# Edge gathers of a two-layer graph kernel: two tiles in 64 fetched row by row by SyncE and ScalarE, one of them half by GpSimd

### What does this kernel compute?

```python
# layer 0: relational
hr  = einsum('ni,rio->rno', x, weight)                 # 3 relations
h   = segment_sum(hr[edge_type, src] * edge_weight[:, None], dst)
x1  = layernorm(x + relu(h))
# layer 1: messages on edges, gated update of nodes
msg = silu(concat([x1[src], x1[dst], edge_attr]) @ W1 + b1) @ W2 + b2
agg = segment_sum(msg, dst) / clip(count, 1)
gate, tr = sigmoid(concat([x1, agg]) @ Wg + bg), tanh(concat([x1, agg]) @ Wt + bt)
out = layernorm(x1 + layernorm(gate * x1 + (1 - gate) * tr))
```

### Which lines change?

Two tiles in each body of 64 are no longer gathered whole, where it was one. In pass one SyncE fetches the 128 rows of the first of them, and ScalarE the second in two halves of 64 rows, one at step 0 and one at step 4 of the body, each behind that step's index loads. In pass two SyncE fetches the first tile in shares of 28, 28, 24, 24 and 24 rows at steps 3 to 7; ScalarE 64 rows of the second in the shares that it had before; GpSimd the other 64 rows with a gather of 64 rows, after the six whole gathers of the last step. ScalarE's index load in pass two stands ahead of its rows where it stood behind them. Semaphores of the rows go from two to four for each queue, and the lists of row numbers are twice as long.

```diff
-HAND_SP = P // 2
-SHARES = (12, 12, 12, 12, 8, 8)
+BY_HAND = 2
+SP_SHARES = (28, 28, 24, 24, 24)
+ACT_SHARES = (12, 12, 12, 12, 8, 8)
+ACT_ROWS = sum(ACT_SHARES)
-def tiles_of(i, s):
+def tiles_of(i, s, by_hand_too=0):
     if by_hand(i, s):
-        return GROUP - 1
+        return GROUP - BY_HAND + by_hand_too
...
 # by_row
-        eng.dma_start(to[r:r + 1, :], table[ds(row), :]).then_inc(done[r % 2], 16)
+        eng.dma_start(to[r:r + 1, :], table[ds(row), :]).then_inc(done[r % len(done)], 16)
...
 # pass one
-        GH = b.sb("GH", [P, P])
-        hand_src, hand_typ = b.sb("hand_src", [1, BODIES * P], I32), b.sb("hand_typ", [1, BODIES * P], I32)
-        hand_idx = b.sb("hand_idx", [1, BODIES * P], I32)
+        GH = b.sb("GH", [P, BY_HAND * P])
+        hand_src, hand_typ = (b.sb(f"hand_{n}", [1, BY_HAND * BODIES * P], I32) for n in ("src", "typ"))
+        hand_idx = hand_src
...
 # pass one, SyncE
-                for r in range(0, HAND_SP, 16):
-                    by_row(nc, sp, mybir.EngineType.SP, hr, hand_idx[0:1, ds(i * P + r, 16)], range(r, r + 16), GH, hand_sp)
+                for r in range(0, P, 16):
+                    by_row(nc, sp, mybir.EngineType.SP, hr, hand_idx[0:1, ds(2 * i * P + r, 16)], range(r, r + 16),
+                           GH[:, 0:P], hand_sp)
...
 # pass one, ScalarE
-                if s == 0 and i is not BODIES:
-                    wait_apart(act, hand_free, i + 1, passed)
-                    for r in range(HAND_SP, P, 16):
-                        by_row(nc, act, mybir.EngineType.Activation, hr, hand_idx[0:1, ds(i * P + r, 16)], range(r, r + 16), GH, hand_act)
+                if s % HALF == 0 and i is not BODIES:
+                    if m == 0:
+                        wait_apart(act, hand_free, i + 1, passed)
+                    for r in range(m * P // 2, (m + 1) * P // 2, 16):
+                        by_row(nc, act, mybir.EngineType.Activation, hr, hand_idx[0:1, ds((2 * i + 1) * P + r, 16)],
+                               range(r, r + 16), GH[:, P:2 * P], hand_act)
...
 # pass two, GpSimd
+            def gather_half(s):
+                col = (s % HALF) * GROUP + GROUP - 1
+                nc.gpsimd.indirect_dma_start(
+                    out=GH[0:P - ACT_ROWS, P:2 * P], out_offset=None, in_=hs,
+                    in_offset=bass.IndirectOffsetOnAxis(ap=meta_sb[s // HALF][0:P - ACT_ROWS, 0, col:col + 1], axis=0),
+                ).then_inc(gathered[s % RING], 16)
...
                 gather(s, tiles_of(i, s))
+                if by_hand(i, s):
+                    wait_apart(pool, hand_free, i + 1, passed)
+                    gather_half(s)
...
 # pass two, SyncE
-                if s >= STEPS - RING and i is not BODIES:
-                    if s == STEPS - RING:
+                late = s - STEPS + len(SP_SHARES)
+                if late >= 0 and i is not BODIES:
+                    if late == 0:
...
-                    n = HAND_SP // RING
-                    first = (s - STEPS + RING) * n
+                    first, n = sum(SP_SHARES[:late]), SP_SHARES[late]
...
 # pass two, ScalarE: ahead of its rows, where it was behind them
+                m = s // HALF
+                if s % HALF == 1 and not (i is BODIES and m == 1):
+                    load(2 * i + m + 1, 1 - m)
...
 # pass two, VectorE
-                    n = GE - P
-                    for part in range(2):
-                        dve.wait_ge(hand_sp[part], 8 * HAND_SP * (i + 1))
-                        dve.wait_ge(hand_act[part], 8 * (P - HAND_SP) * (i + 1))
+                    n = GE - BY_HAND * P
+                    for part in range(4):
+                        dve.wait_ge(hand_sp[part], 4 * P * (i + 1))
+                        dve.wait_ge(hand_act[part], 4 * ACT_ROWS * (i + 1))
```

More of the change, by code:

```diff
@@ L77, in by_hand, with landed @@
     return s == STEPS - 1 and i is not BODIES
-def tiles_of(i, s):
+def tiles_of(i, s, by_hand_too=0):
     if by_hand(i, s):
-        return GROUP - 1
+        return GROUP - BY_HAND + by_hand_too
     return LAST_TILES if is_last(i, s) else GROUP
-def landed(i, s):
-    per_body = STEPS // RING * GROUP - (1 if s % RING == RING - 1 else 0)
-    return 16 * (per_body * i + GROUP * (s // RING) + tiles_of(i, s))
+def landed(i, s, by_hand_too=0):
+    per_body = STEPS // RING * GROUP - (BY_HAND - by_hand_too if s % RING == RING - 1 else 0)
+    return 16 * (per_body * i + GROUP * (s // RING) + tiles_of(i, s, by_hand_too))
 def by_row(nc, eng, engine, table, idx, rows, to, done):
@@ L338, in phase_relational @@
         hand_loaded, hand_ready, hand_free = b.sem("hand_loaded"), b.sem("hand_ready"), b.sem("hand_free")
-        hand_sp = [b.sem(f"hand_sp{i}") for i in range(2)]
-        hand_act = [b.sem(f"hand_act{i}") for i in range(2)]
+        hand_sp = [b.sem(f"hand_sp{i}") for i in range(4)]
+        hand_act = [b.sem(f"hand_act{i}") for i in range(4)]
         passed = keep["passed"]
@@ L364, in _ @@
         def _(sp):
-            sp.dma_start(hand_src[:, :], hand[0:1, 0:BODIES * P]).then_inc(hand_loaded, 16)
-            sp.dma_start(hand_typ[:, :], hand[1:2, 0:BODIES * P]).then_inc(hand_loaded, 16)
+            sp.dma_start(hand_src[:, :], hand[0:1, 0:BY_HAND * BODIES * P]).then_inc(hand_loaded, 16)
+            sp.dma_start(hand_typ[:, :], hand[1:2, 0:BY_HAND * BODIES * P]).then_inc(hand_loaded, 16)
             for to, of in loads:
@@ L477, in aggregate @@
                 for u in range(GROUP):
-                    rows = GH[:, :] if by_hand(i, s) and u == GROUP - 1 else G[s % RING][:, u * P:(u + 1) * P]
+                    h = u - GROUP + BY_HAND
+                    rows = GH[:, h * P:(h + 1) * P] if by_hand(i, s) and h >= 0 else G[s % RING][:, u * P:(u + 1) * P]
                     last = nc.tensor.matmul(out, onehot[:, u * P:(u + 1) * P], rows, start=(u == 0), stop=(u == GROUP - 1))
@@ L487, in step @@
                 if by_hand(i, s):
-                    for n in range(2):
-                        pe.wait_ge(hand_sp[n], 8 * HAND_SP * (i + 1))
-                        pe.wait_ge(hand_act[n], 8 * (P - HAND_SP) * (i + 1))
+                    for n in range(4):
+                        pe.wait_ge(hand_sp[n], 4 * P * (i + 1))
+                        pe.wait_ge(hand_act[n], 4 * P * (i + 1))
                 pe.wait_ge(acc_free, g + 1)
@@ L719, in phase_messages @@
         G = [b.sb(f"mG{i}", [P, GE]) for i in range(RING)]
-        GH = b.sb("mGH", [P, P])
-        hand_rows = [b.sb(f"mhand_rows{i}", [1, P // 2], I32) for i in range(2)]
+        GH = b.sb("mGH", [P, BY_HAND * P])
+        hand_rows = [b.sb(f"mhand_rows{i}", [1, n], I32) for i, n in enumerate((P, ACT_ROWS))]
         pre = [b.sb(f"pre{i}", [P, GE]) for i in range(2)]
@@ L742, in phase_messages @@
         hand_loaded = [b.sem(f"mhand_loaded{i}") for i in range(2)]
-        hand_sp = [b.sem(f"mhand_sp{i}") for i in range(2)]
-        hand_act = [b.sem(f"mhand_act{i}") for i in range(2)]
+        hand_sp = [b.sem(f"mhand_sp{i}") for i in range(4)]
+        hand_act = [b.sem(f"mhand_act{i}") for i in range(4)]
         agg_done = b.sem("magg_done")
@@ L776, in _ @@
         def _(sp):
-            sp.dma_start(hand_rows[0][:, :], hand[0:1, 0:HAND_SP]).then_inc(hand_loaded[0], 16)
+            sp.dma_start(hand_rows[0][:, :], hand[0:1, 0:P]).then_inc(hand_loaded[0], 16)
             sp.wait_ge(w_zeroed, 1)
@@ L785, in step @@
                 sp.dma_start(dst_all[s % RING][:, :], dst_row[ds(g), :].to_broadcast([P, GE])).then_inc(dst_loaded[s % RING], 16)
-                if s >= STEPS - RING and i is not BODIES:
-                    if s == STEPS - RING:
+                late = s - STEPS + len(SP_SHARES)
+                if late >= 0 and i is not BODIES:
+                    if late == 0:
                         wait_apart(sp, hand_free, i + 1, passed)
                         wait_apart(sp, hand_loaded[0], 16 * (i + 1), passed)
-                    n = HAND_SP // RING
-                    first = (s - STEPS + RING) * n
-                    by_row(nc, sp, mybir.EngineType.SP, hs, hand_rows[0][0:1, first:first + n], range(first, first + n), GH, hand_sp)
+                    first, n = sum(SP_SHARES[:late]), SP_SHARES[late]
+                    by_row(nc, sp, mybir.EngineType.SP, hs, hand_rows[0][0:1, first:first + n], range(first, first + n),
+                           GH[:, 0:P], hand_sp)
                     if s == STEPS - 1:
-                        sp.dma_start(hand_rows[0][:, :], hand[0:1, ds((i + 1) * P, HAND_SP)]).then_inc(hand_loaded[0], 16)
+                        sp.dma_start(hand_rows[0][:, :], hand[0:1, ds(2 * (i + 1) * P, P)]).then_inc(hand_loaded[0], 16)
             in_bodies(sp, step)
@@ L806, in _ @@
             act.sem_inc(silu_done, 2)
-            act.dma_start(hand_rows[1][:, :], hand[0:1, HAND_SP:P]).then_inc(hand_loaded[1], 16)
+            act.dma_start(hand_rows[1][:, :], hand[0:1, 2 * P - ACT_ROWS:2 * P]).then_inc(hand_loaded[1], 16)
             act.wait_ge(a_ones, 2)
```

(14 more changed lines are left out.)

### What does the profiler show before the change?

One profiled execution on the slowest core, in us unless ns is written; L12 is line 12 of the kernel. 1 busy time (PEld: TensorE's weight loads), 2 busy tenths in 40 slices (PEclk: granted clock), 3 DMA queues, 4 the chain that ended last, 5 costly groups with the idle time before them and its releaser, 6 DMA issues. The chain is left out here.

```text
span 8248.4 us, 141604 instructions
## 1 busy us (share of the span) xinstructions
PE 4825.5 (59%) x27732; PEld 4455.7 (54%) x27733; DVE 3801.6 (46%) x8505; ACT 713.2 (9%) x853; POOL 6010.9 (73%) x6236
## 2 busy tenths in 40 slices
PE   5333444444444444444567777777777777777763
PEld 3333333444444444444566666666666767777762
DVE  3333333334444444444544444444444555555569
ACT  1000000000000000000211111111111111111125
POOL 4777777777777777777277777777777777777774
PEclk7555666665666666666788888888888899999986
DMA  4111111111111111111544444444444444444422
GB/s 163 56 56 55 56 55 55 56 56 55 56 55 56 55 55 56 55 56 55 161 137 134 137 134 135 136 134 135 136 135 135 135 135 135 135 135 135 135 88 65
DMA packets 429303, 806.55 MB, mean 98 GB/s; under 512 B 168150, under 2 KB 219350, under 8 KB 426870
## 3 DMA queue, kind: packets, MB, share of 16 engines
q0 software_dynamic: 196928, 403.70, 17.1%
q1 hardware_dynamic: 145558, 339.12, 11.9%
q10 hardware_dynamic: 86306, 59.40, 2.3%
HBM read 756.75 MB, written 44.96 MB: 97 GB/s over the span
## 5 line engine op out<-in xcount | busy, mean ns | idle before, releaser
L349 POOL DMA_INDIRECT G<-hr,idx x3077 | 2910.0, 946 | 989.3 <-issue 973.7
L760 POOL DMA_INDIRECT mG<-hs,mmeta_sb x3077 | 2903.5, 944 | 965.9 <-issue 926.5
L479 PE MATMUL ps<-G,S 128*128 128x128 f32 x6160 | 1317.4, 401 | 1803.3 <-DMA G<-hr,idx 1718.8
L479 PEld LDWEIGHTS ps<-G,S 128*128 128x128 f32 x6160 | 1241.3, 308 | 1871.2 <-issue 1014.2
L964 PE MATMUL ps<-Hd,ST 128*128 x6256 | 1062.7, 340 | 973.1 <-DVE ST L847 972.2
L964 PEld LDWEIGHTS ps<-Hd,ST 128*128 128x128 f32 x6256 | 975.7, 246 | 1127.9 <-issue 1127.7
L930 DVE TENSOR_TENSOR pre<-ps,mG 128x1024 f32<-128x1024 f32 (+1 forms) x391 | 472.0, 1207 | 1433.5 <-DMA mG<-hs,mmeta_sb 1290.9
L414 DVE TENSOR_SCALAR S<-ps,rel,w_sb 128x128 f32<-128x128 f32 x3128 | 1033.2, 404 | 14.3
L970 PE MATMUL ps<-A,mS 128*128 128x129 f32 x6256 | 823.3, 288 | 0.0
L970 PEld LDWEIGHTS ps<-A,mS 128*128 128x128 f32 x6256 | 800.6, 206 | 0.0
L958 PE MATMUL ps<-w1e_sb,ea 128*128 128x256 f32 x3128 | 741.5, 380 | 9.5 <-DMA ea<-in_edges 9.5
(11 more groups left out here) (120 smaller groups left out, 2733.6 us busy)
## 6 DMA issues: line engine op xcount, KB each, us to landing
dst_all<-in_dst_row SPq DMA_DIRECT2D x391, 512.0 KB
ea<-in_edges SPq DMA_DIRECT2D x391, 256.0 KB
G<-hr,idx POOLq DMA_INDIRECT x3077
mG<-hs,mmeta_sb POOLq DMA_INDIRECT x3077
GH<-hr SPq DMA_DIRECT2D x3072, 0.5 KB
GH<-hr ACTq DMA_DIRECT2D x3072, 0.5 KB
mGH<-hs ACTq DMA_DIRECT2D x3072, 0.5 KB
mGH<-hs SPq DMA_DIRECT2D x3072, 0.5 KB
```

The source lines that it names most:

```text
L349: nc.gpsimd.indirect_dma_start(out=G[s % RING][:, u * P:(u + 1) * P], out_offset=None, in_=hr, in_offset=bass.IndirectOffsetOnAxis(ap=idx[ ...
L479: last = nc.tensor.matmul(out, onehot[:, u * P:(u + 1) * P], rows, start=(u == 0), stop=(u == GROUP - 1))
L760: nc.gpsimd.indirect_dma_start(out=G[s % RING][:, u * P:(u + 1) * P], out_offset=None, in_=hs, in_offset=bass.IndirectOffsetOnAxis(ap=meta ...
```

### What were the times without the change?

| | |
|---|---|
| median of 3 runs | 8247.09 us (8244.54 to 8253.95) |
| profiled execution, its own time | 8250.59 us |
| its span in the trace | 8248.4 us |
| GpSimd busy | 6010.9 us (73%) |
| TensorE busy | 4825.5 us (59%) |
| VectorE busy | 3801.6 us (46%) |
| ScalarE busy | 713.2 us (9%) |
| 102 to 3890 us (pass one): GpSimd busy, granted clock, DMA share | 2862.93 us, 0.62, 0.20 |
| 4112 to 7880 us (pass two): GpSimd busy, granted clock, DMA share | 2847.61 us, 0.89, 0.42 |

### What was predicted before the run?

GpSimd's gathers were taken to bound both edge passes. From 8247 us, 60 less in pass one, 10 less in pass two and 6.5 more for index arithmetic gave about 8184 us, range 8166 to 8204.

### What happened to the run time?

New time over old: 0.9946, so faster.

| | before | after |
|---|---|---|
| median of 5 runs | 8244.54 us (8241.89 to 8253.95) | 8201.07 us (8197.19 to 8205.26) |
| profiled execution, its own time | 8250.59 us | 8200.35 us |
| its span in the trace | 8248.4 us | 8198.5 us |

The ratio is 0.9946, with a 95% interval of 0.9932 to 0.9961, which is 32 to 56 us: 43.5 us less by the medians, 49.9 us by the two spans. Terms of a few microseconds are therefore read from the traces, not from the times.

A forecast was written before the change was run, and what follows sets the result against it.

The forecast's parts named there:

- The main cause: Both edge passes: GpSimd's gathers bound them at 1.25 us each; one fewer a body in pass one saves 60 us.
- The term that was mis-sized: Pass two: a second whole gather a body becomes one of 64 rows, counted as 10 us less for the pass.
- The added index arithmetic: Start of pass one: index arithmetic on one partition is twice as long, with GpSimd's first gather beside it; +6.5 us.
- The rows by hand arrive in time: Both passes: SyncE's 128 rows take 61 us of a 77.4 us body; ScalarE's second half ends near 2076, before 2081.
- its fallback: Pass one: GpSimd runs ahead in a ring of four, so rows a few microseconds late would cost nothing.
- The way to slower: Both passes: denser row queues slow each other, 0.65 us a SyncE row instead of 0.47, about 8680 us; slower 0.07.

### Why the kernel became faster, and by less than forecast

**The main cause was read rightly: GpSimd's gathers set both passes, and one fewer a body is worth its price.** A whole gather and the gap behind it take 1.2486 us; 48 fewer in pass one are 59.9 us, where 60 were forecast. Pass one, from its first to its last gather, went from 3847.1 to 3797.0 us, and pass two from 3840.7 to 3839.6 us, so all of the gain is pass one's. With pass two put back as it was, the kernel took 0.9939 of the time before (0.9923 to 0.9956), beside 0.9946 (0.9932 to 0.9961) with all of the change, and its pass two took 3840.6 us.

**The term that was mis-sized is pass two's: 10 us forecast for a whole gather turned into one of 64 rows, 1.1 us measured.** The forecast put the saving between nothing and half a gather and took a value near the middle. In the trace a gather of 64 rows takes 0.902 us and a whole one 0.944, so trading 48 of one for 48 of the other can give 2.0 us. With the gather cut to 8 rows it still takes 0.886 us. With it taken out of the body altogether, pass two is 51.8 us shorter, or 57.5 us at equal price of the other gathers. At these three sizes what counts is how many gathers are issued, and hardly how many rows each brings: fetching half a tile by hand bought almost nothing in pass two.

**The added index arithmetic was sized rightly.** Forecast: 6.5 us for a list twice as long, as GpSimd's first gather would stand beside it. Measured: the gather went from 6.75 to 13.15 us while VectorE's instruction went from 6.54 to 12.94. With the arithmetic cut to 16 entries of the list the gather took 1.30 us. The Trainium skill says on its page "SBUF — State Buffer" (section "Who interferes with whom") that a VectorE instruction with two SBUF inputs contends with a GpSimd instruction that reads SBUF; the trace agrees, as this arithmetic reads two lists in SBUF and the gather its row numbers, and the gather ended 1.3 us behind the arithmetic. That it is the two inputs which hold the gather, no run here separates.

**"The rows by hand arrive in time" was wrong, and its fallback held.** The forecast had ScalarE's second half of rows issued by 2076 us, some 5 us ahead of the next use of the tile, which it counted from 2003.12 us, where TensorE's products read the tile. But TensorE waits for these rows ahead of the whole step, and that began 3.1 us earlier, with the products of the gathered tiles, in the timeline before:

```profile
2000.00 3.33 PE L479 MATMUL ps<-G,S 128*128 128x128 f32 x14 [5.71 <-DMA G<-hr,idx]
```

In the trace after, TensorE started 1.4 us behind the issue of the last row, which the forecast had not counted either. So nearly all of the margin was not there, and the rows came last 46 times in 48 bodies; TensorE stood ahead of these steps for 360 us in all, where it had stood for 247 us before, mostly for gathers. The forecast had added that a few microseconds late cost nothing, since GpSimd runs ahead in a ring of four buffers. That held in all but one body, where GpSimd stood 3.0 us longer than usual.

**Not in the sum:** the first gather starts at 108.5 us, where it was at 104.0. The lines of before, then of after, for the first load of the lists and for VectorE's first index arithmetic:

```profile
98.49 0.30 SPq L365 DMA_DIRECT2D hand_src<-in_hand  x1
...
102.69 0.19 DVE L403 SCALAR_TENSOR_TENSOR idx<-meta_sb 128x32 int32<-128x32 int32 x1 [3.86 <-DMA w_sb<-in_wts]
```

```profile
101.08 0.31 SPq L367 DMA_DIRECT2D hand_src<-in_hand  x1
...
107.22 0.19 DVE L408 SCALAR_TENSOR_TENSOR idx<-meta_sb 128x32 int32<-128x32 int32 x1 [5.81 <-DMA w_sb<-in_wts]
```

VectorE waits 1.95 us longer for the edge weights, and in all five profiles with the longer lists that wait is 5.8 to 6.3 us; the two loads of twice the length, issued beside them, are the likely cause, which no run tests alone. The other 2.6 us are there before the first of these loads, which starts at 98.2 to 101.1 us in these five profiles, so they differ between profiles in which all up to there is the same code. The late start and the lone wait are 7.5 us that the forecast had not counted, and pass two gave 8.9 us less: 16.4 us. Against them, the stretch between the passes and that behind pass two were 3.2 us shorter. That is the difference between the 63.5 us that were forecast and the 49.9 us between the spans, but for 0.4 us. All three misses went the same way, and the time came out near the upper end of the range (8204 us).

**The way to slower did not come.** It would have needed 0.65 us a row on SyncE. One body of pass one, before and after:

```profile
2005.88 30.24 SPq L101 DMA_DIRECT2D GH<-hr  x64
```

```profile
206.05 62.35 SPq L103 DMA_DIRECT2D GH<-hr  x128
```

SyncE issued 128 rows in 62.35 us, 0.49 us a row where it had been 0.47, and ScalarE 64 rows in 30.4 us where it took 30.0. Pass two kept up with a body of 77.4 us once the 64-row gather was gone.

### What carries over to other kernels?

Where an engine that issues gathers is the limit, count instructions and not rows: a piece of a gather costs nearly a gather (0.886 us for 8 rows, 0.944 for 128), so work is worth moving off it only in whole instructions. A set-up step on another engine belongs in the sum when the limiting engine's first instruction stands beside it. When a late transfer is judged, compare with how long its consumer stood at that place before, and look at who waits for the consumer: 113 us more of waiting on TensorE cost the limiting engine 3.0 us. And count a deadline from the wait, not from the instruction that reads the data.

### What was not expected of the hardware?

A gather's price is nearly flat in its rows: 0.886 us for 8, 0.903 for 64, 0.944 for 128, each followed by about 0.30 us. And the price of the same whole gather differs a little between profiles: a median of 944 ns in four and 947 ns in two, also in a pass whose code was the same, which over 3,029 gathers moved a pass by 5.7 to 6.3 us, some 12 us for both. Each profile is one execution of another kernel, so whether the execution or the program makes this difference is open. The kernel before, unchanged, had medians of 8244.54 and 8259.82 us at two times; no trace shows where those 15 us lie.
